# V projections of four tiles first, V's weights in chunks, new unit lists and an earlier max-row load in an attention and expert block on eight cores

### Which function is being tuned?

```python
x = x + attention(layernorm(x))      # x is 2 x 1024 x 512, float32
x = x + experts(layernorm(x))

def attention(x):                    # 32 heads of 16
    q, k, v = x @ Wq.T + bq, x @ Wk.T + bk, x @ Wv.T + bv
    scores = q @ k.T / sqrt(16)      # per head, causal
    return softmax(scores) @ v @ Wo.T + bo

def experts(x):                      # 8 experts of rank 16, top 2
    probs = softmax(x @ router_w.T + router_b)
    gates = top two of probs, divided by their sum
    h = x @ A.T                      # per expert, 512 to 16
    return (h * gate of its expert) @ Bm * 0.5
```

### What was edited?

The order of the projections becomes V of tiles 0 and 1 (interleaved chunk by chunk), K of tile 0's first half, V of tiles 2 and 3, and then the rest, one stack after another. V's weights, one transfer of 1 MB before, come in four transfers, most of them ahead of x tiles 2 and 3. The high and low parts are made in the new order on ScalarE, GpSimd and VectorE. Of the max units of tiles 1, 2 and 3, 15, 10 and 5 now run ahead of the round before theirs, where it was 16 of each; the last tile's units are spread over 11 steps, not 7. VectorE empties all but one of a projection's units ahead of its own part of the split, not half of them. The four stacks become one tensor; the mask rows of tiles 1 to 3 go in one pair of transfers; the max rows of tile 1 are loaded ahead of xq, bo and the late weights. The diff is cut: the reordered lists of small operations on the three engines are left out in part.

```diff
--- before
+++ after
@@ -58,9 +58,9 @@
-PROJ = [("k", 0, 0), ("k", 1, 0), ("k", 2, 0), ("k", 0, 1), ("q", 0, 0), ("k", 2, 1), ("k", 1, 1),
-        ("v", 0, 0), ("v", 1, 0), ("v", 2, 0), ("v", 3, 0), ("q", 1, 0), ("v", 4, 0), ("q", 2, 0),
-        ("k", 3, 0), ("v", 5, 0), ("v", 6, 0), ("q", 3, 0), ("v", 7, 0), ("k", 3, 1)]
+PROJ = [("v", 0, 0), ("v", 1, 0), ("k", 0, 0), ("v", 2, 0), ("v", 3, 0), ("k", 0, 1), ("q", 0, 0),
+        ("k", 1, 0), ("v", 4, 0), ("k", 1, 1), ("q", 1, 0), ("v", 5, 0), ("k", 2, 0), ("k", 2, 1),
+        ("v", 6, 0), ("q", 2, 0), ("k", 3, 0), ("q", 3, 0), ("k", 3, 1), ("v", 7, 0)]
-CUT_AFTER = {2: [("wv", 0), ("wv", 1)], 3: [("w", 4)], 4: [("wv", 2), ("wv", 3)], 10: [("w", 5)], 12: [("w", 6)],
-             15: [("w", 7)]}
+CUT_AFTER = {8: (4,), 11: (5, 6), 14: (7,)}
@@ -116,8 +107,9 @@
 NU = len(UNITS)
-LAST_UNITS = TT - 1
-EARLY = 16
+LAST_UNITS = TT + 3
+EARLY = (NU, 15, 10, 5)
@@ -163,7 +155,7 @@
-ROOMS = {9: 6, 10: 6, 11: 2, 12: 5, 13: 3, 14: 2, 15: 2, 16: 6, 17: 1, 18: 6, 19: 3}
+ROOMS = {11: 6, 12: 3, 13: 4, 14: 7, 15: 2, 16: 4, 17: 1, 18: 4, 19: 9}
@@ -178,17 +170,17 @@
     items = [("max unit", 0, v) for v in range(NU)] + [("max unit", 1, v) for v in range(4)]
-    items += [("max rows", 0)] + [("max unit", 1, v) for v in range(4, EARLY)]
+    items += [("max rows", 0)] + [("max unit", 1, v) for v in range(4, EARLY[1])]
     for u in ROOMS:
...
     for t in range(NT - 1):
-        items = [("max unit", t + 1, v) for v in range(EARLY, NU)]
+        items = [("max unit", t + 1, v) for v in range(EARLY[t + 1], NU)]
         if t + 2 < NT:
...
         if t + 2 < NT:
-            items += [("max rows", t + 1)] + [("max unit", t + 2, v) for v in range(2, EARLY)]
+            items += [("max rows", t + 1)] + [("max unit", t + 2, v) for v in range(2, EARLY[t + 2])]
         else:
@@ -376,19 +372,22 @@
             load_x(1)
+            load_wv(0)
+            load_wv(1)
             load_x(2)
+            load_wv(2)
+            load_wv(3)
+            load_x(3)
             load_weight(0)
-            load_x(3)
             load_x(4)
+            sp.dma_start(bias_qk[:, 0, :], bq).then_inc(s_bias, 16)
+            sp.dma_start(bias_qk[:, 1, :], bk).then_inc(s_bias, 16)
             load_x(5)
-            load_weight(1)
             load_x(6)
             load_x(7)
+            load_weight(1)
             load_weight(2)
             load_weight(3)
-            sp.dma_start(bias_qk[:, 0, :], bq).then_inc(s_bias, 16)
-            sp.dma_start(bias_qk[:, 1, :], bk).then_inc(s_bias, 16)
-            sp.dma_start(wv_stage[:, :, :], wv).then_inc(s_wv, 16)
             sp.dma_start(kpos_row[:, :], kpos[0:CH].rearrange("(a n) -> a n", a=1).to_broadcast([P, CH])).then_inc(s_pos, 16)
@@ -396,10 +395,12 @@
             sp.dma_start(rb_row[:, :], rb.to_broadcast([P, E])).then_inc(s_small, 16)
-            def mask_rows(t):
-                sp.dma_start(ks(t)[MASK_ROW:ROWS], k_rows[:, :].unsqueeze(1).to_broadcast([TT + MROWS, HT, L])).then_inc(s_rows[t], 16)
-                sp.dma_start(qs[MASK_ROW:MAX_ROW, t, :, :],
-                             q_rows[:, :].unsqueeze(1).to_broadcast([TT, HT, NQ])).then_inc(s_rows[t], 16)
+            def mask_rows(t0, t1):
+                k_all = stacks[MASK_ROW:ROWS, t0:t1, :, :].rearrange("p t j l -> p (t j) l")
+                q_all = qs[MASK_ROW:MAX_ROW, t0:t1, :, :].rearrange("p t j n -> p (t j) n")
+                sp.dma_start(k_all, k_rows[:, :].unsqueeze(1).to_broadcast([TT + MROWS, (t1 - t0) * HT, L])).then_inc(s_rows[t0], 16)
+                sp.dma_start(q_all, q_rows[:, :].unsqueeze(1).to_broadcast([TT, (t1 - t0) * HT, NQ])).then_inc(s_rows[t0], 16)
@@ -424,27 +425,25 @@
                             sp.dma_start(qs[term:TERMS:NTERMS, t, :, :], split[:, b, part, 0:NQ]).then_inc(s_moved[b], 16)
+            move_parts(0)
             load_weight(4)
-            move_parts(0)
-            move_parts(1)
-            move_parts(3)
-            move_parts(4)
             load_weight(5)
+            for n in range(1, 4):
+                move_parts(n)
             load_weight(6)
-            move_parts(2)
-            move_parts(6)
-            move_parts(5)
-            move_parts(7)
+            for n in range(4, 6):
+                move_parts(n)
             load_weight(7)
-            move_parts(8)
             sp.wait_ge(s_pool, POOL_CONSTS - 2)
             sp.wait_ge(s_masks, 2)
-            mask_rows(0)
+            mask_rows(0, 1)
+            for n in range(6, 8):
+                move_parts(n)
             load_max_rows(sp, 0)
-            for n in range(9, NSPLIT):
+            for n in range(8, NSPLIT):
                 move_parts(n)
-            for t in range(1, NT):
-                mask_rows(t)
+            mask_rows(1, NT)
+            load_max_rows(sp, 1)
             sp.wait_ge(s_proj, NPROJ)
@@ -452,7 +451,6 @@
             sp.dma_start(bo_row[:, :], bo.to_broadcast([P, D])).then_inc(s_xq, 16)
-            load_max_rows(sp, 1)
             sp.dma_start(wo_sb[:, :, :], wo).then_inc(s_wo, 16)
@@ -576,35 +576,40 @@
                                ACT.Copy).then_inc(s_v, 1)
+            wv_high(0)
             xT_high(0)
...
+            act.wait_ge(s_pool, POOL_CONSTS)
+            copy_v(0)
+            copy_v(1)
+            normalise_x(5)
...
@@ -711,26 +716,6 @@
-            x_moments(0)
-            x_moments(1)
-            normalise_x(0)
-            normalise_x(1)
...
@@ -808,28 +793,45 @@
                                   op=ALU.subtract).then_inc(s_q3, 1)
-            rest_1(0)
+            x_moments(0)
+            x_moments(1)
+            normalise_x(0)
+            normalise_x(1)
...
-            for u in range(2, NPROJ):
+            for u in range(5, NPROJ):
                 items = AFTER_PROJ[u]
-                half = len(items) // 2
+                ahead = max(0, len(items) - 1)
+                for x in items[:ahead]:
+                    empty(x)
                 if PROJ[u][0] != "v":
                     rest_1(u)
-                for x in items[:half]:
+                for x in items[ahead:]:
                     empty(x)
-                if u == 6:
+                if u == 8:
                     causal_masks()
...
                     part_3(u)
-                for x in items[half:]:
@@ -993,31 +995,28 @@
+                passes = [(a, b, k) for a, b in ((0, 0), (1, 0), (0, 1)) for k in range(KC)]
+                for q, (a, b, k) in enumerate(passes):
                     for i in TILES_AT.get((u, q), ()):
...
+                    tokens = TT if kind == "q" else (c + 1) * TPC if kind == "k" else t + 1
+                    if (a, b, k) == (0, 0, 0):
+                        pe.wait_ge(s_xhi, tokens)
+                    if (a, b, k) == (1, 0, 0):
+                        pe.wait_ge(s_xlo, tokens)
...
@@ -1027,7 +1026,34 @@
                         fill(x)
+            def project_first_two():
+                transpose_normed(0)
+                transpose_normed(1)
+                bank = [banks[:, PROJ_BANK + t, :] for t in range(2)]
+                for k in range(KC):
+                    pe.wait_ge(s_vhi, k + 1)
+                    for t in range(2):
+                        if k == 0:
+                            pe.wait_ge(s_xhi, t + 1)
+                        project_v(bank[t], t, 0, 0, k, k == 0, False)
+                    for t in range(2):
+                        if k == 0:
+                            pe.wait_ge(s_xlo, t + 1)
+                        project_v(bank[t], t, 1, 0, k, False, False)
+                transpose_normed(2)
+                for k in range(KC):
+                    pe.wait_ge(s_vlo, k + 1)
+                    for t in range(2):
+                        m = project_v(bank[t], t, 0, 1, k, False, k == KC - 1)
+                        if k == KC - 1:
+                            m.then_inc(s_proj, 1)
+            project_first_two()
+            for u in range(2, NPROJ):
                 project(u, AFTER_PROJ[u])
```

More of the change, by code:

```diff
@@ L70 @@
 TPC = CH // P
-TILES_AT = {(0, 0): (0, 1), (0, 4): (2,), (0, 8): (3,), (0, 16): (4,), (1, 2): (5,), (1, 11): (6,), (2, 9): (7,)}
+TILES_AT = {(2, 0): (3,), (3, 0): (4,), (3, 6): (5,), (4, 0): (6,), (4, 6): (7,)}
 X_BANKS = (0, 1, 6, 7)
@@ L79 @@
 DVE_NORMS = tuple(i for i in range(TT) if i not in ACT_NORMS)
-X_LOW_LAST = (2,)
-PIECES = [("k", 0), ("k", 1), ("k", 2), ("q", 0), ("q", 1), ("q", 2), ("k", 3), ("q", 3)]
-PLACES = (0, 1, 2, 3, 0, 3, 2, 1)
+PIECES = [("k", 0), ("q", 0), ("k", 1), ("q", 1), ("k", 2), ("q", 2), ("k", 3), ("q", 3)]
+PLACES = (0, 1, 2, 3, 0, 1, 2, 3)
 STAGE = 4
-CUT_AFTER = {2: [("wv", 0), ("wv", 1)], 3: [("w", 4)], 4: [("wv", 2), ("wv", 3)], 10: [("w", 5)], 12: [("w", 6)],
-             15: [("w", 7)]}
+CUT_AFTER = {8: (4,), 11: (5, 6), 14: (7,)}
 def place_before(n):
@@ L272, in block_kernel @@
         qs = sb("qs", [P, NT, HT, NQ], BF16)
-        stacks = [sb(f"ks{t}", [P, HT, L], BF16) for t in range(NT)]
```

(124 more changed lines are left out.)

### Where does the old version spend its time?

One profiled execution on the slowest core, in us unless ns is written; L12 is line 12 of the kernel. 1 busy time (PEld: TensorE's weight loads), 2 busy tenths in 40 slices (PEclk: granted clock), 3 DMA queues, 4 the chain that ended last, 5 costly groups with the idle time before them and its releaser, 6 DMA issues.

```text
span 170.3 us, 3550 instructions; the slowest of 8 cores (164.8 to 170.3 us)
## 1 busy us (share of the span) xinstructions
PE 147.1 (86%) x1328; PEld 97.7 (57%) x1328; DVE 110.8 (65%) x295; ACT 79.6 (47%) x152; POOL 45.8 (27%) x110
## 2 busy tenths in 40 slices
PE   0479989999999999895899929999998899998743
PEld 0369768886576775662455515555665675665321
DVE  3797874674969679576879926889982330045351
ACT  3228796741133251216448306475668665483310
POOL 4475909700030302000222301223223530222000
PEclk9999999999999999999789975999999999999985
DMA  6798864659752541542454774000000000000003
GB/s 146 226 308 283 248 178 123 194 119 272 208 149 67 136 78 18 159 119 75 126 61 58 183 220 171 4 2 4 0 4 2 4 2 4 0 4 0 0 0 123
DMA packets 15928, 17.35 MB, mean 102 GB/s; under 512 B 2656, under 2 KB 12384, under 8 KB 15656
## 3 DMA queue, kind: packets, MB, share of 16 engines
q1 hardware_dynamic: 15912, 17.14, 37.7%
HBM read 7.93 MB, written 0.52 MB: 50 GB/s over the span
## 4 chain that ended last, share of the span: by engine, by line
PE 64%; DVE 17%; ACT 9%; DMA 4%; POOL 2%; issue 2%; SPq 0%; DVEq 0%; ACTq 0%; POOLq 0%
PE banks L961 11%; PE banks L1063 10%; PE banks L1016 10%; PE banks L1048 8%; PE banks L1020 8%; DVE junk L755 5%; PE banks L1071 4%; PE banks L1023 3%; DMA qs<-mt 3%; DVE rest L801 2%; DVE mx L758 2%; ACT split L565 2%; PE banks L922 2%; ACT pt L649 2%; DMA ks<-in_x 2%
## 5 line engine op out<-in xcount | busy, mean ns | idle before, releaser
L649 ACT ACTIVATE pt<-banks 128x512 f32<-128x512 f32 (+3 forms) x72 | 41.2, 599 | 29.7 <-PE banks L1048 29.0
L755 DVE CUSTOM_DVE_ANT_0 junk<-banks,strip 128x512 bf16<-128x512 f32 x64 | 42.6, 685 | 5.3 <-PE banks L961 5.1
L961 PE MATMUL banks<-ks,qs 96*128 96x512 bf16 x96 | 37.4, 407 | 3.2 <-DVE mx L755 2.3
L524 POOL TENSOR_SCALAR_AFFINE_SELECT pt<-pt 32x128 f32<-32x128 f32 x64 | 19.6, 309 | 67.7 <-ACT pt L649 67.0
L1048 PE MATMUL banks<-qs,ks 106*128 106x128 bf16 (+7 forms) x288 | 28.7, 226 | 4.4 <-DMA qs<-mt 3.3
L1048 PEld LDWEIGHTS banks<-qs,ks 106*128 106x128 bf16 x288 | 21.5, 101 | 16.1 <-issue 5.4
L758 DVE TENSOR_REDUCE mx<-banks 128x1 f32<-128x512 f32 x32 | 22.0, 687 | 5.9 <-PE banks L961 5.8
L1063 PE MATMUL banks<-pt,vg 128*32 128x128 f32 (+7 forms) x576 | 24.4, 288 | 0.6 <-POOL pt L524 0.6
L961 PEld LDWEIGHTS banks<-ks,qs 96*128 96x128 bf16 x96 | 9.3, 100 | 18.9 <-DVE mx L755 9.2
L495 POOL TENSOR_TENSOR w_lo<-ks,w_hi 128x512 fp32r<-128x512 f32 x8 | 10.3, 1285 | 30.0 <-ACT w_hi L549 30.0
L1063 PEld LDWEIGHTS banks<-pt,vg 128*32 128x32 f32 x576 | 13.3, 112 | 7.6 <-issue 2.6
(11 more groups left out here) (95 smaller groups left out, 186.0 us busy)
## 6 DMA issues: line engine op xcount, KB each, us to landing
ks<-split SPq DMA_DIRECT2D x48, 128.0 KB, 2.4
ks<-in_x SPq DMA_DIRECT2D x8, 256.0 KB, 6.2
qs<-split SPq DMA_DIRECT2D x24, 64.0 KB, 2.0
ks<-in_wk SPq DMA_DIRECT2D x4, 256.0 KB, 6.7
ks<-in_wq SPq DMA_DIRECT2D x4, 256.0 KB, 5.6
ks<-in_wv SPq DMA_DIRECT2D x1, 1024.0 KB, 9.7
wo_sb<-in_wo SPq DMA_DIRECT2D x1, 1024.0 KB, 6.8
ks<-k_rows SPq DMA_DIRECT2D x4, 160.0 KB
```

What stands on the lines that cost most here:

```text
L524: pool.affine_select(out=blk, in_=blk, compare_op=ALU.is_ge, fill=0.0, base=0, pattern=[[0, HG], [1, OWN]], channel_multiplier=-1).then_in ...
L649: act.activation(dst, src, ACT.Exp, scale=Q_SCALE).then_inc(s_exp, 1)
L755: dve.tensor_tensor_reduce(junk[:, AT[x] % RING, :], ring_bank(x), strip[:, :], 1.0, LOW, ALU.add, ALU.max, dst).then_inc(s_emptied, 1)
L961: pe.matmul(bank, qs[0:TERMS, t, j, i * P:(i + 1) * P], ks(t)[0:TERMS, j, c * CH:(c + 1) * CH], start=True, stop=True).then_inc(s_filled, 1)
```

### How fast was the old version?

| | before |
|---|---|
| measured, median of 3 | 171.79 us (170.42 to 172.0) |
| profiled execution | a run of its own, no device time recorded; span 170.3 us on the slowest core |
| spans of the 8 cores | 164.8 to 170.3 us |
| TensorE (PE) busy | 147.1 us, 86% |
| VectorE (DVE) busy | 110.8 us, 65% |
| ScalarE (ACT) busy | 79.6 us, 47% |
| GpSimd (POOL) busy | 45.8 us, 27% |
| chain that ended last | PE 64%, DVE 17%, ACT 9%, DMA 4%, POOL 2% |

### What was expected?

TensorE was taken to bound the kernel from about 24 us on, a chain of waits through loads, first norm and splits before that. Sum: 171.8 - 4.0 - 3.3 - 2.0 = 162.5 us, range 157.5 to 168.5.

### What happened to the run time?

Change in run time: +7.3%.

The changed kernel takes 183.54 us (median of 5, 182.92 to 185.38), the kernel before in the same comparison 171.52 us: ratio 1.0727, 95% interval 1.0669 to 1.0784. It is 12.0 us slower; 162.5 us was forecast. The profiled execution of the changed kernel took 185.38 us, its span on the slowest core is 183.3 us.

A forecast was written before the change was run, and what follows sets the result against it.

The forecast's parts named there:

- The step on the max rows: Between rounds 0 and 1: tile 1's transposed maxima issued ahead of mask rows, xq and bo; 3.3 us of TensorE idle gone.
- 2.0 us of clock: Behind the idle time before round 1: 2.0 us counted of about 3.3 us lost to TensorE's lower granted clock.
- The forecast's rival: VectorE can't empty nine units, merged mask rows hold back the maxima: about 173 us; slower by over 1%: 0.04.
- shorter lists of early units: Round 0, VectorE without a gap: fewer units of late tiles are worth at most 1 us, none of it counted.
- The first term: Early stretch: five large projections, not three, done when the last x tile is ready; 5.5 us less 1.5, net 4 us.
- 1.5 us for this and for later x tiles together: Taken back from the first gain: V's 1 MB loads ahead of later x tiles, and bunched maximum units load VectorE.

### Why was the prediction wrong?

**The main cause: the max rows of tile 1 were held back by mask rows.** The forecast said that issuing them ahead of xq and the output bias would end TensorE's wait of 3.3 us before round 1. The change did that, and the wait became 8.6 us. This is the step that failed: it took the issue times of the kernel before for those of the changed one. The SyncE queue issues one thing after another, and in the changed kernel it stood idle until 73.3 us for the max rows of tile 0 (66.5 us before), then issued the moves of four projections (three before) back to back, about 3.8 to 4.6 us each, until 91.1 us. Only then, 8 us later than before, came the mask rows of tiles 1 to 3 (576 KB into 8 and 10 partitions), and behind them the max rows. The transposed maxima had been ready since 90.1 us, and TensorE had nothing left to do from 95.5 us on; the max rows landed at 104.1 us. This cost more than idle time: the granted clock was 0.50, the 1.2 GHz level, from 100 to 110 us. With tile 1's mask rows sent with tile 0's, and the other two tiles' behind the max rows, the kernel took 170.98 us in place of 183.54 us: these 12.6 us are as much as the whole loss, though they overlap with the second cause below. Splitting the merged mask-row transfer in three, at the same place, left the wait at 7.8 to 8.1 us; starting the mask rows 2.0 to 4.5 us earlier, by the moves of one Q projection issued ahead of the wait for tile 0's max rows, left 4.9 to 5.6 us of it. So it is what stands ahead of the max rows, and when that starts.

The Trainium skill, in DMA: Bandwidth & Descriptors, section Queues, rings and completion order, says that on each DMA engine the descriptors of a queue are consumed in ring order. The trace of the changed kernel agrees with that: the second transfer of tile 1's max rows, 4 KB, stands on the chain with 6.1 us from its issue to its landing behind the mask rows, where such a transfer took 1.6 us at the shortest and 2.4 us at the median.

**The step on the max rows was right for the kernel that it was priced on.** Put alone into the kernel before, it gave 166.98 us against 171.97 us, 5.0 us, where 3.3 us of wait and 2.0 us of clock had been counted. What failed is the reading of the rows: they showed mask rows, xq and bias ahead of the max rows, and only the latter two were taken to matter, with the issue times of the kernel before. The mask rows' start at 83 us was no constant. It hung on when tile 0's max rows were ready and on the order of moves and max rows, both of which the change had altered. The forecast's rival did name the merged mask-row transfer, but as something that holds the max rows back as long as xq did; it was priced at 173 us, and the chance of a kernel slower by over 1% at 0.04, as if it could only undo the gain.

**A second cause: shorter lists of early units.** The forecast set them at nothing or a small gain, because they relieve VectorE in round 0. They do a little: with the new order of projections, the first half of round 0 takes 8.5 us with the old lists and 7.3 us with the new ones. (In the kernel before it took 11.9 us on the slowest core, part of it at a clock of 0.77 to 0.89; and VectorE was not without a gap there, as the forecast had it, but busy 3.2 of 5 us from 83 to 88 us and all the time from 88 to 93 us.) But the units come back in rounds 1 and 2, and the max rows of the next tile, which wait for the last of them, come near the end of a round. Tile 2's were transposed at 119.7 us with round 1's work ending at 122.6 us, and the wait of 1.85 us behind it came with a clock of 0.50 for most of 10 us on the slowest core. With the old lists alone the changed kernel took 178.06 us, 5.5 us less, and this wait was gone. With the mask rows already put right, the old lists took it from 170.98 to 168.46 us, 2.5 us.

**The first term, 4 us from V projections in the early stretch, never arrived.** The forecast took the early stretch for room in which TensorE could finish two more large projections. It was not: TensorE was busy 11.3 of 12.5 us from 8.0 to 20.5 us in the kernel before, and 9.9 of 12.3 us up to 20.3 us in the changed one. The kernel before starts its third projection, and later its seventh (start us, us, operation), at

```profile
20.49 1.08 PE L1020 MATMUL banks<-xT_hi,w_hi 128*128 128x512 f32 x4
...
31.51 1.07 PE L1020 MATMUL banks<-xT_hi,w_hi 128*128 128x512 f32 x4
```

and the changed kernel starts its third at 20.31 us and its sixth at

```profile
30.70 1.07 PE L1019 MATMUL banks<-xT_hi,w_hi 128*128 128x512 f32 x4
```

So at 20.5 us both had finished two. At 30.7 us the changed kernel had five large ones, the kernel before four, one Q projection of half the length, and two thirds of a further large one. Five large projections were indeed done when the last x tile was in, but that tile was transposed at 28.9 us and not at 22.6 us. Behind this stretch TensorE lost ground: the last projection ended at 80.4 us and not at 77.4 us, with 2.9 us of idle time from 30.9 us on where it had been 0.8 us. VectorE by stretch on core 0, after (start and end us, length, busy, clock, DMA share, GB/s):

```profile
40.00:50.00 10.00, 6.50 (x15) 1.00 0.67 174
50.00:60.00 10.00, 8.38 (x20) 1.00 0.55 126
60.00:70.00 10.00, 9.55 (x27) 1.00 0.62 164
70.00:77.00 7.00, 6.09 (x15) 1.00 0.08 20
77.00:83.00 6.00, 6.00 (x18) 1.00 0.57 152
```

And core 0 of the kernel before:

```profile
40.00:50.00 10.00, 8.36 (x20) 1.00 0.87 229
50.00:60.00 10.00, 7.69 (x21) 1.00 0.38 92
60.00:70.00 10.00, 7.82 (x21) 1.00 0.29 53
70.00:77.00 7.00, 5.15 (x13) 1.00 0.57 150
77.00:83.00 6.00, 4.54 (x12) 1.00 0.33 88
```

Units begin at 45.0 us, not at 40.3 us, since V goes first and K and Q of the first tile later. About as many units, of 0.6 us each, then have to fit into less time: VectorE is busy 9.55 of 10 us from 60 to 70 us and without a gap from 77 to 83 us, where nine units stand beside the last projection. The forecast charged 1.5 us for this and for later x tiles together. With mask rows and lists both put right, round 1 begins at 98.8 to 100.3 us on the eight cores; in the kernel before with only the max rows moved it begins at 96.1 to 99.0 us. The times are 168.46 and 166.98 us. Both have the old lists and next to no wait for max rows, and differ mainly in the order of the projections and what goes with it. So the new order gained nothing and probably costs about 1.5 us; the intervals of the two ratios (0.9709 to 0.9841 and 0.9628 to 0.9781) overlap, so that the size is not settled.

### What carries over to other kernels?

When a small late transfer gates a stage, list everything that the same queue issues ahead of it and when the first of that starts, in the order of the changed program; issue times of the old trace hold only as long as nothing earlier in the queue waits for something new. Put bulk that is needed later behind the small transfer, and bulk that needs no input well ahead. Work moved out of a full stage must be followed to the stage where it lands, and to what that stage gates: relief of VectorE in round 0 became late max rows in rounds 1 and 2.

### What did the runs show of the hardware?

- The mask rows, written into 8 and 10 partitions, moved slowly: the slowest core shows 59 GB/s from 95 to 100 us, while they were under way, and about 200 GB/s for moves from 61 to 68 us. 576 KB at 59 GB/s is about 10 us, an estimate from these rows; the max rows landed 13 us after the issue of the mask rows began.
- Issue itself was held back: the first of the two max-row transfers behind the mask rows occupied SyncE's queue for 5.1 us and the second for 3.6 us, where the median is 0.6 us. With the mask rows split in three pairs, part of this time moved to their own issue: 1.6 to 2.4 us for the second and third, in place of 0.9 us.
- A short wait can cost a clock fall on one core and none on another of the same execution. Ahead of round 2 in the changed kernel, core 0 waited 1.85 us and had 0.50 and 0.55 in the next two stretches of 5 us; core 7 waited 1.32 us and kept 1.00. Ahead of round 3, cores 0 and 2 both waited 0.62 us; core 0's clock was 0.50 from 149 to 151 us, core 2's stayed at 1.00. The Trainium skill, in TensorE: Matmul & The Clock Gate, section Part 1: The HAM clock gate, gives the two levels 2.4 and 1.2 GHz by how busy the array has been. The trace agrees with the two levels, its lowest granted clock being 0.50. The time of a kernel is that of the slowest of eight cores, so a fall on one core can be enough to lengthen it.
